# A table of steps and spare banks for the chain of a four-batch decoder layer

### What does this kernel compute?

```python
# x, ctx: (4, 256, 256); w_gate, w_up: (32, 256, 96); w_down: (32, 96, 256); all float32
def layer(x):
    # 1: self-attention, causal, 16 heads; Xn = layernorm with gain and bias
    Xn = norm(norm(x), ln_g, ln_b)
    A = softmax(where(causal, Q @ K.T / sqrt(16), -inf))
    x = x + (A @ V) @ Wo + bo
    # 2: scales per row and 128 columns, and per 128x128 block of ctx
    x = x + einsum('emk,enk->emn', round_fp8(norm(x)), round_fp8(ctx))
    # 3: 32 experts, the best 8 of each token, weights from a softmax
    z = norm(x)
    probs = softmax(z @ router_w.T)
    rw, sel = top_k(probs, 8);  rw = rw / sum(rw)
    for e in range(32):
        w_e = sum(where(sel == e, rw, 0))
        acc += (silu(z @ w_gate[e]) * (z @ w_up[e])) @ w_down[e] * w_e
    return x + acc
```

### What was edited?

Every piece of every batch gets a step of its own, and a bank of its own among 6 and 7, from two tables. In steps, before and after (batches 0, 1, 2, 3):

| piece | before | after |
| --- | --- | --- |
| transpose | 23, 31, 39, 47 | 22, 30, 43, 50 |
| project | 25, 33, 41, 52 | 24, 32, 45, 52 |
| LN2 | 27, 35, 43, 54 | 26, 34, 47, 54 |
| round | 30, 38, 46, 57 | 29, 37, 50, 56 |
| context1 | 35, 43, 51, 62 | 35, 41, 55, 61 |
| transpose3 | 38, 46, 54, 65 | 38, 44, 58, 64 |
| logits | 44, 48, 57, 67 | 42, 46, 60, 66 |
| first hidden / first turn | 48 / 54 | 47 / 52 |
| routing tables | 51, 70 | 49, 69 |

"low", "residual", "softmax" and "weights" now follow their piece by a fixed one or two steps. Within a step GpSimd's residue ptl and ScalarE's cast pth move behind the chain pieces. ScalarE's exponential stays ahead of them. A memset that nothing read is removed.

```diff
-AT = {"transpose": 2, "low": 3, "project": 4, "residual": 5, "LN2": 6, "scales": 7, "round": 9, "turn": 12,
-      "context0": 13, "context1": 14, "LN3": 16, "transpose3": 17, "low3": 18}
-AT_LAST = {"transpose": 2, "low": 3, "project": 7, "residual": 8, "LN2": 9, "scales": 10, "round": 12, "turn": 15,
-           "context0": 16, "context1": 17, "LN3": 19, "transpose3": 20, "low3": 21}
-LOGITS = (23, 19, 20, 22)
+AT = {"transpose": (22, 30, 43, 50), "project": (24, 32, 45, 52), "LN2": (26, 34, 47, 54),
+      "scales": (27, 35, 48, 55), "round": (29, 37, 50, 56), "turn": (33, 39, 52, 58), "context0": (34, 40, 54, 59),
+      "context1": (35, 41, 55, 61), "LN3": (37, 43, 57, 63), "transpose3": (38, 44, 58, 64),
+      "logits": (42, 46, 60, 66)}
+BANK = {"transpose": (6, 6, 7, 6), "project": (6, 6, 7, 6), "turn": (7, 6, 7, 6), "context0": (6, 6, 6, 6),
+        "context1": (7, 7, 7, 6), "transpose3": (7, 6, 7, 7), "logits": (6, 6, 7, 6)}
 
 
 SPLIT_HI_AT = {43: 0, 45: 1}
-SPLIT_LO_AT = {44: ((0, 0), (0, 1)), 45: ((0, 2),), 47: ((1, 0),), 48: ((1, 1),), 49: ((1, 2),)}
-ROUTE_AT = (51, 70)
-FIRST_HIDDEN = 48
-FIRST_TURN = 54
+SPLIT_LO_AT = {43: ((0, 0), (0, 1)), 44: ((0, 2),), 47: ((1, 0),), 48: ((1, 1),), 49: ((1, 2),)}
+ROUTE_AT = (49, 69)
+FIRST_HIDDEN = 47
+FIRST_TURN = 52
...
-        def output_bank(b):
-            return M0 if b == NB - 1 else M1
-
-        def logits_bank(b):
-            return M1 if b == 1 else M0
-
         def rows_of(step, name):
 
-            for b in range(NB):
-                at = dict(AT_LAST if b == NB - 1 else AT)
-                at.update(logits=LOGITS[b], softmax=LOGITS[b] + 1, weights=LOGITS[b] + 2)
-                if step == NPAIR * b + (LAG + AV_LAG + NPAIR - 1) + at[name]:
-                    return b
-            return None
+            return AT[name].index(step) if step in AT[name] else None
+
+        def bank_of(name, b):
+
+            return ps[:, BANK[name][b], :]
...
-                m = step - LAG
-                if 0 <= m < NB * NPAIR:
-                    pool.wait_ge(g["ph16"], m + 1)
-                    pool.tensor_tensor(ptl[m % 3][:, :], pt[:, m % 2], pth[m % 3][:, :], ALU.subtract
-                                       ).then_inc(g["pl16"], 1)
                 m = step - LAG - AV_LAG
                 if 0 <= m < NB * NPAIR and m % HB == HB - 1:
                     divide_heads(pool, m // HB)
                 q = step - FIRST_TURN
                 if q >= 0:
                     turn_tmul(pool, q)
-                for ln, name in ((1, "residual"), (2, "context1")):
-                    b = rows_of(step - (ln == 2), name)
+                for ln, name in ((1, "project"), (2, "context1")):
+                    b = rows_of(step - 1, name)
                     if b is not None:
                         rsqrt(pool, ln, b)
...
                     pool.tensor_tensor(xqb[:, o], xq3[:, o], xq2[:, o], ALU.subtract).then_inc(g["qsb"], 1)
+                m = step - LAG
+                if 0 <= m < NB * NPAIR:
+                    pool.wait_ge(g["ph16"], m + 1)
+                    pool.tensor_tensor(ptl[m % 3][:, :], pt[:, m % 2], pth[m % 3][:, :], ALU.subtract
+                                       ).then_inc(g["pl16"], 1)
                 for r, part in SPLIT_LO_AT.get(step, ()):
...
                         act.wait_ge(g["pl16"], m - 1)
                     act.activation(pt[:, m % 2], TB[:, :, P:512], ACT.Exp, scale=DH ** -0.5).then_inc(g["e_ready"], 1)
-                    act.wait_ge(g["e_ready"], m + 1)
-                    if m == 2:
-                        act.wait_ge(g["rp"], 32)
-                    if m >= 3:
-                        act.wait_ge(g["av_ready"], m - 2)
-                    act.activation(pth[m % 3][:, :], pt[:, m % 2], ACT.Copy).then_inc(g["ph16"], 1)
                 q = step - FIRST_TURN
...
+                if 0 <= m < NB * NPAIR:
+                    act.wait_ge(g["e_ready"], m + 1)
+                    if m == 2:
+                        act.wait_ge(g["rp"], 32)
+                    if m >= 3:
+                        act.wait_ge(g["av_ready"], m - 2)
+                    act.activation(pth[m % 3][:, :], pt[:, m % 2], ACT.Copy).then_inc(g["ph16"], 1)
...
-                        take(M0 + t, "x2", 8 * b + 4 * (t + 1))
+                        take(BANK[f"context{t}"][b], "x2", 8 * b + 4 * (t + 1))
...
-                b = rows_of(step, "low")
+                b = rows_of(step - 1, "transpose")
                 if b is not None:
                     low_rows(b)
-                b = rows_of(step, "low3")
+                b = rows_of(step - 1, "transpose3")
                 if b is not None:
                     low3_rows(b)
```

More of the change, by code:

```diff
@@ L127, in decoder_layer @@
     mask_t = sb("mask_t", [P, 2, P], BF16)
-    zeros_bf = sb("zeros_bf", [P, HALF], BF16)
     xs = sb("xs", [P, NT, D], F32)
@@ L514, in route @@
                 dve.wait_ge(g["lg"], b + 1)
-                dve.tensor_reduce(lmx[:, t2], ps[:, logits_bank(b), 0:2 * NE].rearrange("p (t e) -> p t e", t=2),
+                dve.tensor_reduce(lmx[:, t2], bank_of("logits", b)[:, 0:2 * NE].rearrange("p (t e) -> p t e", t=2),
                                   AX.X, ALU.max, negate=True).then_inc(g["lmxs"], 1)
@@ L606, in _ @@
         def _(pool):
-            pool.memset(zeros_bf[:, :], 0.0).then_inc(g["yzero"], 1)
             pool.memset(vs[:, :, :, 0, DH:VW], 1.0).then_inc(g["yzero"], 1)
@@ L618, in _ @@
                                    ).then_inc(g["zl"], 1)
-            pool.wait_ge(g["yzero"], 3)
+            pool.wait_ge(g["yzero"], 2)
             for i in (2, 3):
@@ L731, in routing_out @@
                 act.wait_ge(g["wtp"], h + 1)
-                act.activation(wT_sb[:, h * HALF:(h + 1) * HALF], ps[0:NE, M1, :], ACT.Copy
+                act.activation(wT_sb[:, h * HALF:(h + 1) * HALF], ps[0:NE, M0, :], ACT.Copy
                                ).then_inc(g["wte"], 1)
@@ L778, in _ @@
                     act.wait_ge(g["qtp"], b + 1)
-                    act.activation(xqt[:, b % 2].rearrange("p k s -> p (k s)"), bf16_bank(M0), ACT.Copy
+                    act.activation(xqt[:, b % 2].rearrange("p k s -> p (k s)"), bf16_bank(BANK["turn"][b]), ACT.Copy
                                    ).then_inc(g["qev"], 1)
@@ L792, in _ @@
                     act.wait_ge(g["atp"], b + 1)
-                    act.activation(zth[:, :, bs(b)], ps[:, M0, :].rearrange("p (k s) -> p k s", k=KT), ACT.Copy
-                                   ).then_inc(g["ah"], 1)
+                    act.activation(zth[:, :, bs(b)], bank_of("transpose", b).rearrange("p (k s) -> p k s", k=KT),
+                                   ACT.Copy).then_inc(g["ah"], 1)
                 b = rows_of(step, "transpose3")
@@ L797, in _ @@
                     act.wait_ge(g["ytp"], b + 1)
-                    act.activation(zth[:, :, bs(b)], ps[:, M1, :].rearrange("p (k s) -> p k s", k=KT), ACT.Copy
-                                   ).then_inc(g["yh"], 1)
-                b = rows_of(step, "softmax")
+                    act.activation(zth[:, :, bs(b)], bank_of("transpose3", b).rearrange("p (k s) -> p k s", k=KT),
+                                   ACT.Copy).then_inc(g["yh"], 1)
+                b = rows_of(step - 1, "logits")
                 if b is not None:
@@ L803, in _ @@
                     for t in range(2):
-                        act.activation(ex[:, 2 * b + t], ps[:, logits_bank(b), t * NE:(t + 1) * NE], ACT.Exp,
+                        act.activation(ex[:, 2 * b + t], bank_of("logits", b)[:, t * NE:(t + 1) * NE], ACT.Exp,
                                        bias=lmx[:, 2 * b + t:2 * b + t + 1]).then_inc(g["exs"], 1)
+                if 0 <= m < NB * NPAIR:
[5 more added lines that the diff above has]
+                    act.activation(pth[m % 3][:, :], pt[:, m % 2], ACT.Copy).then_inc(g["ph16"], 1)
                 if step in ROUTE_AT:
@@ L918, in routing_in @@
             def routing_in(h):
-                take(M1, "wte", h + 1)
+                take(M0, "wte", h + 1)
                 pe.wait_ge(g["wrts"], 2 * (h + 1))
                 for t in range(4):
-                    mm = pe.transpose(ps[0:NE, M1, t * P:(t + 1) * P], wrt[:, 4 * h + t, :], ident)
+                    mm = pe.transpose(ps[0:NE, M0, t * P:(t + 1) * P], wrt[:, 4 * h + t, :], ident)
                 mm.then_inc(g["wtp"], 1)
@@ L1034, in _ @@
                             pe.wait_ge(g["cev"], NB)
-                        take(M0 + t, "x2", 8 * b + 4 * (t + 1))
+                        take(BANK[f"context{t}"][b], "x2", 8 * b + 4 * (t + 1))
                         for k in range(KT):
-                            mm = pe.matmul(ps[:, M0 + t, k * D:(k + 1) * D], xqt[:, b % 2, k, t * P:(t + 1) * P],
+                            mm = pe.matmul(bank_of(f"context{t}", b)[:, k * D:(k + 1) * D], xqt[:, b % 2, k, t * P:(t + 1) * P],
                                            cqt[:, b, k], start=(k == 0), stop=True, skip_group_check=True)
```

(34 more changed lines are left out.)

### What does the profiler show before the change?

The page is one execution under the profiler, slowest core; times in us unless marked ns, Lnnn a source line. Parts: engine busy times, 40 slices in busy tenths (PEclk is TensorE's granted clock), DMA queues, the critical chain, the costliest instruction groups (busy, mean ns, idle before and its releaser), DMA issues.

```text
span 406.6 us, 5800 instructions
## 1 busy us (share of the span) xinstructions
PE 338.4 (83%) x2037; PEld 265.0 (65%) x2037; DVE 234.2 (58%) x458; ACT 204.4 (50%) x328; POOL 282.3 (69%) x225
## 2 busy tenths in 40 slices
PE   0369658799988847467799898998999999999995
PEld 0247446456665635455588677886888888888883
DVE  4786687766577576655555474544543544444433
ACT  2226422389876978521665444735454454445331
POOL 3363276968878979493488786749896877986830
PEclk9999998999996969559699999999999999999999
DMA  7400000026000000000852674364664665466101
GB/s 230 155 1 0 2 0 1 6 65 172 2 6 2 6 0 2 0 2 22 235 168 67 174 195 133 95 162 115 191 172 130 177 193 166 122 164 202 61 0 52
DMA packets 53053, 37.05 MB, mean 91 GB/s; under 512 B 36025, under 2 KB 46689, under 8 KB 53025
## 3 DMA queue, kind: packets, MB, share of 16 engines
q1 hardware_dynamic: 52528, 35.93, 31.8%
q10 hardware_dynamic: 496, 0.76, 0.6%
HBM read 35.36 MB, written 1.18 MB: 90 GB/s over the span
## 4 chain that ended last, share of the span: by engine, by line
PE 65%; DVE 13%; ACT 8%; POOL 6%; issue 3%; DMA 2%; SPq 1%; POOLq 0%; DVEq 0%; ACTq 0%
PE ps L444 50%; POOL ptl L656 2%; PE ps L938 2%; DMA wraw<-in_L_attn_Wo 2%; PE ps L886 2%; ACT pt L766 2%; DVE pl L1200 2%; PE ps L942 2%; PE ps L1100 2%; DVE hl L543 2%; PE ps L959 2%; DVE mx L1331 2%; PE ps L887 2%; PE ps L962 1%; DVE stats L1133 1%
## 5 line engine op out<-in xcount | busy, mean ns | idle before, releaser
L343 POOL TENSOR_TENSOR gl<-wstage,gh 128x768 fp32r<-128x768 f32 x48 | 88.7, 1851 | 20.5 <-ACT gh L428 20.5
L356 POOL TENSOR_TENSOR tg<-sg,wb 128x512 f32<-128x512 f32 x48 | 70.1, 1461 | 26.9 <-ACT sg L414 25.1
L543 DVE TENSOR_TENSOR hl<-hf,hh 128x512 fp32r<-128x512 f32 x48 | 53.3, 1111 | 42.4 <-ACT hh L418 42.4
L444 PE MATMUL ps<-zth,gh 128*128 128x512 f32 x192 | 77.1, 402 | 0.7 <-ACT sg L414 0.7
L444 PE MATMUL ps<-ztl,gh 128*128 128x512 f32 x192 | 75.9, 395 | 0.0
L444 PE MATMUL ps<-zth,gl 128*128 128x512 f32 x192 | 75.9, 395 | 0.0
L539 DVE TENSOR_TENSOR hf<-ps,tg 128x512 f32<-128x512 f32 x48 | 33.1, 691 | 56.9 <-POOL tg L356 56.8
L418 ACT ACTIVATE hh<-hf 128x512 fp32r<-128x512 f32 x48 | 30.2, 630 | 70.3 <-DVE hf L539 70.3
L656 POOL TENSOR_TENSOR ptl<-pt,pth 128x768 f16<-128x768 f32 x32 | 52.8, 1653 | 11.1 <-ACT pth L772 10.8
L428 ACT ACTIVATE gh<-wstage 128x768 fp32r<-128x768 f32 x48 | 39.9, 839 | 21.3 <-PE ps L444 11.8
L444 PEld LDWEIGHTS ps<-zth,gh 128*128 128x128 f32 x192 | 37.0, 193 | 8.9 <-ACT sg L414 1.1
(11 more groups left out here) (154 smaller groups left out, 636.3 us busy)
## 6 DMA issues: line engine op xcount, KB each, us to landing
wstage<-in_L_ffn_w_gate SPq DMA_DIRECT2D x32, 192.0 KB, 3.8
wstage<-in_L_ffn_w_up SPq DMA_DIRECT2D x32, 192.0 KB, 4.3
wstage<-in_L_ffn_w_down SPq DMA_DIRECT2D x16, 384.0 KB, 5.0
wb<-routing_t SPq DMA_DIRECT2D x32, 192.0 KB, 3.0
wb<-routing_t SPq DMA_DIRECT2D x32, 128.0 KB, 2.9
wb<-routing_t SPq DMA_DIRECT2D x32, 64.0 KB, 2.7
xs<-in_x SPq DMA_DIRECT2D x4, 256.0 KB, 7.8
cw<-in_ctx SPq DMA_DIRECT2D x1, 1024.0 KB, 9.9
```

What stands on the lines that cost most here:

```text
L343: pool.tensor_tensor(gl[:, r % 2, part], wstage[:, r % 2, part], gh[:, r % 2, part].bitcast(F32), ALU.subtract).then_inc(g["glo"], 1)
L356: pool.tensor_tensor(tg[:, q % 2], sg[:, q % 2], wb[:, r % 2, c], ALU.mult).then_inc(g["tmul"], 1)
L444: mm = pe.matmul(dst, a, b, start=first and k == 0 and j == 0, stop=last and k == n - 1 and j == 2, skip_group_check=True)
L543: dve.tensor_tensor(hl[:, q % 3], hf[:, q % 2], hh[:, q % 3].bitcast(F32), ALU.subtract).then_inc(g["hlo"], 1)
```

### How long did it take before?

| what | before |
| --- | --- |
| measured time, median of 3 (lowest to highest) | 408.4 us (408.3 to 410.16) |
| profiled execution, its own time / its span | 408.42 us / 406.6 us |
| mean granted TensorE clock | 0.944 |
| TensorE busy (matmul) | 338.4 us, 83% |
| GpSimd busy | 282.3 us, 69% |
| VectorE busy | 234.2 us, 58% |
| ScalarE busy | 204.4 us, 50% |

### What was predicted before the run?

Outside the gap before the expert turns, TensorE was taken to bound the kernel. 408.4 us less 12 us of waits plus 5 us for the routing table gave 401.4 us; the forecast was 401.5 us, range 396 to 407.

### Faster or slower?

The kernel now needs 1.4% more time.

The change made the kernel slower: 415.47 us, median of 4 runs (414.5 to 416.28), beside 409.28 us for the kernel before in the same comparison. The ratio is 1.0135, 95% interval 1.0092 to 1.0177. The forecast was 401.5 us, range 396 to 407.

What follows compares the result with a forecast made beforehand.

Steps and rivals of the forecast that it cites:

- The change leaves the work alone, so the time is TensorE's work plus its idle time.: Whole kernel: TensorE's work stays unchanged, so time can fall only through its idle time, which lies where attention ends.
- Up to 12 us of waits go, about 5 come back for the routing table.: Gap before the expert turns: up to 12.0 us of TensorE waits go; the routing table's wait takes over about 5.
- The waits that were named: Where attention ends: third-norm transposes wait 8.4 us for ScalarE, the last batch's transposes 3.6 us for GpSimd's division.
- the table's wait: Before the first turn: the routing table must still be stored and loaded, estimated to take over about 5 us.
- the clock one microsecond either way: In the shorter gap before the turns: the clock adds or removes perhaps a microsecond around 401.4 us.
- Batch 2's third norm moves to turn 6, where matmuls cover it.: Expert turns: batch 2's third norm moves from before turn 0 to turn 6, covered by matmuls; no cost was put down.
- The way to a slower kernel that was named: Attention's loop: some ten waiting pieces add a microsecond each, gap keeps half its idle time: about 411 us; slower 0.08.

### Why was the prediction wrong?

**The main cause.** The change moves chain pieces into steps in which VectorE and GpSimd have no room for them, and the forecast put nothing down for that. The largest loss is batch 2's chain under the first expert turns, which do not cover it. From VectorE's product of turn 0 to that of turn 21 the kernel before takes 94.2 us and the change 102.2 us, for almost the same matmuls (415 and 419). That takes back more than the 6.7 us that the shorter gap before the turns gives. With batches 2 and 3 and the turns put back to their old steps, the turns took 94.2 us again, but attention and gap took 5 to 7 us more (by which trace stands for the change), and the kernel 415.1 us, as slow as the change. So this move as a whole brings nothing. What is left is attention, which is 4.5 us longer; the new order of the pieces, alone in the kernel before, made it 5.1 us longer and the kernel 412.5 us.

**Where the 7.9 us in the turns go.** TensorE's idle time in turns 0 to 21 goes from 94.22 - 90.59 = 3.6 us to 102.15 - 93.49 = 8.7 us. The other 2.9 us are busy time at a lower mean clock (0.97 instead of 0.99) and four more matmuls. In turns 0 to 5 VectorE is busy for 17.93 us where it was 13.66. Step 56 is the clearest. It holds batch 3's rounding and batch 2's context residual and third statistics, and the chain that ended last runs through them one by one (kernel after, 212 to 225 us; start, us, what):

```profile
212.62 1.44 DVE xq L497
...
215.07 0.62 DVE xs L1262 x2
...
215.71 0.76 DVE stats L1126 x2
...
217.10 0.70 POOL rstd L314
...
218.06 1.25 POOL xq L672
...
219.39 1.62 POOL xqb L674
221.01 1.80 POOL gl L336
222.82 1.23 POOL tg L349
```

VectorE rounds batch 3 (xq), adds batch 2's context (xs) and takes its statistics. GpSimd has waited 3.3 us for these, and then does the power rstd of batch 2, the rounding of batch 3 (xq, xqb) and a weight half (gl) before it comes to tg, which turn 5 needs. From hf of turn 4 to that of turn 5 it is 7.2 us, where it was 4.8. With GpSimd's part of this rounding cut to a sixteenth it was 5.35 us, and the kernel took 413.3 us (ratio 1.0046 instead of the change's 1.0135). With VectorE's pieces of both batches cut instead, turns 0 to 4 took 18.3 us instead of 20.4, from turn 4 to turn 5 it still took 7.2, and the kernel 413.4 us (ratio 1.0071, interval just meeting the change's). So each of the two engines, working off its pieces in order, holds up turns of its own; it is not one busy engine.

**Where attention's 4.5 us go.** 3.9 us of them arise from step 20 to step 29. At about 116 us VectorE collects the heads, adds batch 0's residual and takes its statistics before it comes to the row maxima, and TensorE waits 1.9 us for these. From 121.0 to 129.8 us it is then never idle, at a granted clock of 0.50. Over the ten steps its idle time grows by 0.7 us and its busy time by 3.2 us. With projection, residual, statistics, scales and rounding of batches 0 and 1 one step later, the transposes left where the change has them, this stretch was back at 21.1 us and a clock of 1.00. But then the loss came later, and attention took 62.7 us all the same. With the order alone it comes in the last five steps (19.6 us instead of 15.3), where GpSimd's rounding stands ahead of the residue for which an exponential waits. The early steps trade one stall for the other, which is why the kernel with all early pieces a step later took 416.2 us, no different from the change.

**"The change leaves the work alone, so the time is TensorE's work plus its idle time."** The sum holds, but its first term was taken as fixed. Between the profiles TensorE's busy time rose from 338.4 to 343.8 us with the same 2037 matmuls, and its idle time rose by only 0.7 us. This step failed by attention's 4.5 us: TensorE was idle there for 10.7 us instead of 11.2, and busy for 50.8 instead of 45.8, at a mean granted clock of 0.75 instead of 0.88.

**"Up to 12 us of waits go, about 5 come back for the routing table."** The waits that were named went, and the table's wait came at its price. The third-norm transposes and the last batch's transposes waited 12.0 us before and 2.3 us after; TensorE waits 4.4 us for the first product, held by the table's store and load (1.68 and 3.22 us). But 4.0 us for the low half of batch 1's third transposes and 1.4 us for a rounded block are new, and were not foreseen. The stretch from the last exponential to turn 0 is 6.7 us shorter, where the forecast was 7, yet TensorE's idle time in it fell by only 3.3 us (14.7 to 11.4). The other 3.4 us are busy time, 20.1 us instead of 23.4, at a clock of 0.88 instead of 0.67; the forecast gave the clock one microsecond either way. In the two kernels that are the same program up to turn 0 the stretch took 33.1 us, 5.0 us less than before. So the size was met partly by luck.

**"Batch 2's third norm moves to turn 6, where matmuls cover it."** This is the step that failed most: the cost under the turns was put at nothing and measured 7.9 us. It was argued from TensorE being busy all the time from 300 to 340 us. That stretch has no chain in it, and says nothing about turns that must share VectorE and GpSimd with two batches.

**The way to a slower kernel that was named: chain pieces ahead of cast and residue hold up attention.** It came true in part, with smaller terms than it was given. Ten microseconds were put on attention's loop, and half the gap's idle time (14.7 us) on the gain, which gives the 411 us that were named. Attention became 5.1 us longer with the order alone (412.5 us, ratio 1.007, 1.0029 to 1.0111) and 4.5 us longer in the change. By these 4.5 us and the 6.7 us of the gap alone the change would have been the faster kernel; what turns the sum is the 7.9 us in the turns, which this way did not have.

Undoing the order in the change is no cure: 420.0 us. There the transposes follow one step behind the division, the old order puts a 1.6 us residue between them, TensorE waits 2.0 us, and the granted clock is 0.58 from 111 to 115 us (before, the same matmuls ran at 1.00 up to step 29). Attention takes 64.7 us with the change's steps and the old order, 61.6 with both new, 62.1 with the new order alone and 57.05 with both old. So the new steps cost attention 7.7 us under the old order and nothing (-0.5 us) under the new one. The early steps alone, with all else as before, were not run.

**What stays open.** Where the 7.7 us of attention in the change with the old order arise was followed only up to step 23 (3.5 us). To move only batch 1's later pieces forward, with the new order and the early steps and with batch 2 and the turns as before, was tried: it is the kernel that took 415.1 us. Against the same kernel without it (413.8 us) the gap gained 4.1 us and attention lost 4.1. Batch 2's move without batch 3's and the earlier first turn was not run. The loss in turns 5 to 21 (3.2 of the 7.9 us) was measured but not traced piece by piece.

### What carries over to other kernels?

A gap that is filled by moving work behind it is only closed if the stage behind has room on the engines that do the moved work, in the steps where it lands; the bottleneck engine's full row says nothing about that. Here VectorE was busy for 13.7 of 22.9 us and GpSimd for 16.6, and the pieces of another batch stretched the five turns by 4.7 us. Cut both traces at events (last exponential, first product of turn 0, of turn 21) rather than at round times: a gain of 6.7 us and losses of 4.5 and 7.9 us then stand apart, which the total of +6 us hides. Split each stretch into idle and busy time of TensorE too: half of the gap's gain and most of attention's loss were clock, not waiting.

### What did the hardware show?

A short stall was followed by a dear stretch at the lower clock. In the kernel after TensorE is busy for 7.88 of the 10 us from 110 to 120 us (9.24 before), and then the granted clock is 0.54 for ten microseconds in which it is never idle (0.78 before, with 8.52 us busy). These are the kernel after's rows, and the same four matmuls at 2.4 and at 1.2 GHz, from the chain that ended last:

```profile
110.00:120.00 10.00, 7.88 (x90) 5.61 (x90) 7.26 (x19) 7.08 (x11) 6.67 (x7) 1.00 0.02 6
120.00:130.00 10.00, 10.00 (x90) 6.70 (x89) 7.26 (x17) 6.35 (x9) 8.31 (x9) 0.54 0.01 2
...
113.86 0.44 PE ps L931 x4
...
122.27 0.73 PE ps L931 x4
```

VectorE's subtraction hl took 0.69 us with GpSimd idle for all but its last 0.1 us, and 1.92 us beside GpSimd's gl. The timeline of the kernel after:

```profile
204.93 1.85 POOL L336 TENSOR_TENSOR gl<-wstage,gh 128x768 fp32r<-128x768 f32 x1 [1.18 <-ACT gh L421]
205.40 1.92 DVE L536 TENSOR_TENSOR hl<-hf,hh 128x512 fp32r<-128x512 f32 x1 [0.85 <-ACT hh L411]
...
278.90 0.69 DVE L536 TENSOR_TENSOR hl<-hf,hh 128x512 fp32r<-128x512 f32 x1 [0.70 <-ACT hh L411]
```

The first hl ends at 207.32, 0.54 us after gl (206.78). The Trainium skill, "SBUF — State Buffer", section "SBUF: two separate sides", says that VectorE with two SBUF inputs and GpSimd take turns at one pair of ports for whole instructions, and that the later one is blocked; the trace agrees. In turns 0 to 5 the five hl took 5.9 us, where they took 4.1 before, so that 1.8 us of VectorE's extra 4.3 us there may well be waiting inside an instruction, not work.
